# A second buffer for the relu of the last Fourier layer

### What is the reference?

```python
for i in range(4):
    x1 = fourier_layer(h, fw[i])              # rfft2, 12 x 12 modes at both ends mixed, irfft2
    x1 = relu(conv1x1(x1, w1_w[i], w1_b[i]))
    x1 = conv1x1(x1, w2_w[i], w2_b[i])
    h = h + x1
h = conv1x1(relu(conv1x1(h, q1_w, q1_b)), q2_w, q2_b)
h = layernorm(h + attention(h))
h = layernorm(h + experts(h))
```

### Which lines change?

Odd pairs of the last layer put their relu into the first 2,048 elements per partition of `H`, which nothing reads any more after the last `mix`; even pairs keep `R`. The relu of pair `n` then waits for the transpositions of pair `n - 2` instead of pair `n - 1`. Because the buffer depends on the pair's parity, the loops of ScalarE and VectorE take two pairs a round. TensorE's and GpSimd's programs are as before.

```diff
+        def r_last(m):
+            return R[:] if m % 2 == 0 else H[:].rearrange("p k x t i -> p (k x t i)")[:, 0:2048].rearrange("p (i g w x) -> p i g w x", i=2, g=32, w=16)
...
+            def relu_last(n, m):
+                act.wait_ge(pe_b, n + 1)
+                if m:
+                    act.wait_ge(rt_ready, 2 * n - 2)
+                dst = r_last(m).rearrange("p i g w x -> p w (i g) x")
+                for g in range(4):
+                    act.activation(dst[:, 4 * g:4 * g + 4], ps[:, g, :].rearrange("p (w a x) -> p w a x", w=4, x=2), ACT.Relu).then_inc(r_ready, 1)
...
-            with act.Fori(0, BP - 1) as t:
-                n = (L - 1) * BP + t
-                v0_copy(n)
-                zt_last_copy(n + 1)
-                relu(n)
-            n = (L - 1) * BP + BP - 1
+            with act.Fori(0, BP // 2 - 1) as t:
+                for u in range(2):
+                    n = (L - 1) * BP + 2 * t + u
+                    v0_copy(n)
+                    zt_last_copy(n + 1)
+                    relu_last(n, 2 + u)
+            n = (L - 1) * BP + BP - 2
             v0_copy(n)
-            relu(n)
+            zt_last_copy(n + 1)
+            relu_last(n, 2)
+            v0_copy(n + 1)
+            relu_last(n + 1, 3)
...
+            def turn_last(n, m, i):
+                if i == 0:
+                    ve.wait_ge(r_ready, 4 * n + 4)
+                    ve.wait_ge(pe_g, n)
+                ve.transpose(RT[:, i].rearrange("p a b c d -> p (a b c d)"), r_last(m)[:, i].rearrange("p a b c -> p (a b c)")).then_inc(rt_ready, 1)
...
-            turn_r(n, 0)
-            turn_r(n, 1)
-            with ve.Fori(2, BP) as t:
-                n = l * BP + t
-                v1_copy(n)
-                add_g(n - 2, t - 2)
-                turn_r(n - 1, 0)
-                turn_r(n - 1, 1)
+            turn_last(n, 0, 0)
+            turn_last(n, 0, 1)
+            with ve.Fori(1, BP // 2) as t:
+                for u in range(2):
+                    n = l * BP + 2 * t + u
+                    v1_copy(n)
+                    add_g(n - 2, 2 * t + (u - 2))
+                    turn_last(n - 1, u - 1, 0)
+                    turn_last(n - 1, u - 1, 1)
```

More of the change, by code:

```diff
@@ L1042, in _ @@
             v1_copy(n + 1)
-            turn_r(n, 0)
-            turn_r(n, 1)
-            with ve.Fori(2, BP) as t:
-                n = l * BP + t
-                v1_copy(n)
-                add_g(n - 2, t - 2)
-                turn_r(n - 1, 0)
-                turn_r(n - 1, 1)
+            turn_last(n, 0, 0)
[7 more added lines that the diff above has]
+                    turn_last(n - 1, u - 1, 1)
             n = l * BP + BP - 1
             add_g(n - 1, BP - 2)
-            turn_r(n, 0)
-            turn_r(n, 1)
+            turn_last(n, 1, 0)
+            turn_last(n, 1, 1)
             add_g(n, BP - 1)
```

### What does the profiler show before the change?

How to read it: one execution, slowest core, us unless ns; L and a number is a source line. 1 busy time by engine, 2 the same in 40 slices (tenths; PEclk the granted TensorE clock), 3 DMA queues, 4 the chain that set the end, 5 groups by cost and what they waited for, 6 DMA issues and landing times.

```text
span 1259.4 us, 88023 instructions
## 1 busy us (share of the span) xinstructions
PE 1082.2 (86%) x40142; PEld 659.4 (52%) x40142; DVE 891.8 (71%) x1355; ACT 595.6 (47%) x1136; POOL 188.1 (15%) x227
## 2 busy tenths in 40 slices
PE   3879999999689999998689999997699996587895
PEld 2645555555555555554545555554556553254453
DVE  4748888888458888888278888887367775085498
ACT  2435555555245555554245555553477774023252
POOL 0010011111000111110001111110011118630000
PEclk9989999999989999999799999999899998797798
DMA  5000300000002000000003000000026100000001
GB/s 226 2 3 19 131 0 0 0 0 0 5 3 112 37 0 0 0 0 1 5 2 150 0 0 0 0 0 2 5 29 82 23 0 13 1 1 1 1 9 26
DMA packets 41734, 27.93 MB, mean 22 GB/s; under 512 B 39752, under 2 KB 40904, under 8 KB 41160
## 3 DMA queue, kind: packets, MB, share of 16 engines
q1 hardware_dynamic: 41672, 26.97, 7.3%
HBM read 25.92 MB, written 1.05 MB: 21 GB/s over the span
## 4 chain that ended last, share of the span: by engine, by line
PE 59%; ACT 15%; issue 10%; DVE 7%; POOL 4%; DVEq 0%; ACTq 0%; POOLq 0%
ACT R L763 14%; PE ps L466 10%; PE ps L445 9%; PE ps L493 9%; PE ps L477 9%; PE ps L518 4%; PE ps L537 4%; PE ps L505 3%; DVE RT L969 2%; PE ps L429 2%; PE ps L703 2%; PE ps L697 2%; PE ps L722 2%; POOL fws L1301 1%; POOL G L1306 1%
## 5 line engine op out<-in xcount | busy, mean ns | idle before, releaser
L763 ACT ACTIVATE R<-ps 128x512 f32<-128x512 f32 x512 | 271.3, 622 | 208.8 <-PE ps L466 183.4
L969 DVE STREAM_TRANSPOSE RT<-R 128x1024 f32<-128x1024 f32 x256 | 313.4, 1235 | 36.1 <-ACT R L763 22.6
L1257 POOL COPY Zs<-Z 128x288 f32 (+1 forms) x128 | 92.6, 724 | 780.3 <-PE ps L429 722.4
L974 DVE STREAM_TRANSPOSE UT<-ps 128x512 f32<-128x512 f32 x192 | 186.2, 1043 | 0.0
L429 PEld LDWEIGHTS ps<-w1c,Zs 64*32 64x32 f32 x12288 | 132.2, 107 | 99.4 <-issue 98.8
L429 PE MATMUL ps<-w1c,Zs 64*32 64x64 f32 x12288 | 154.3, 229 | 11.6 <-POOL Zs L1257 7.3
L505 PE MATMUL ps<-RT,qs 128*32 128x256 f32 x2048 | 139.7, 388 | 26.9 <-ACT R L763 9.9
L445 PE MATMUL ps<-cs,Zt 64*64 64x64 f32 x8192 | 153.6, 224 | 9.5 <-issue 5.7
L445 PEld LDWEIGHTS ps<-cs,Zt 64*64 64x64 f32 x8192 | 135.6, 137 | 44.8 <-issue 40.0
L466 PE MATMUL ps<-V,cs 25*64 25x512 f32 x2048 | 146.3, 620 | 5.9 <-ACT V L777 1.1
L757 ACT COPY V<-ps 128x512 f32<-128x512 f32 x192 | 105.2, 601 | 76.5 <-PE ps L445 76.5
(11 more groups left out here) (179 smaller groups left out, 918.3 us busy)
## 6 DMA issues: line engine op xcount, KB each, us to landing
fws<-in_fw SPq DMA_DIRECT2D x4, 4608.0 KB, 14.0
fws<-in_x SPq DMA_DIRECT2D x64, 64.0 KB
out<-fws SPq DMA_DIRECT2D x16, 64.0 KB, 2.1
cs<-in_const SPq DMA_DIRECT2D x1, 825.5 KB, 7.7
sm<-in_small SPq DMA_DIRECT2D x1, 435.0 KB, 5.2
fws<-in_ew SPq DMA_DIRECT2D x12, 16.0 KB, 2.1
R<-in_ew SPq DMA_DIRECT2D x1, 192.0 KB, 2.3
pbd<-in_pT SPq DMA_DIRECT2D x4, 0.4 KB
```

What stands on the lines that cost most here:

```text
L763: act.activation(r_part(g), ps[:, g, :].rearrange("p (w a x) -> p w a x", w=4, x=2), ACT.Relu).then_inc(r_ready, 1)
L969: ve.transpose(RT[:, i].rearrange("p a b c d -> p (a b c d)"), R[:, i].rearrange("p a b c -> p (a b c)")).then_inc(rt_ready, 1)
L974: ve.transpose(UT[:, :, 16 * j:16 * j + 16].rearrange("p m c -> p c m"), ps[:, 6 + j, :].rearrange("p (c x) -> p c x", x=32)).then_inc(ut_ ...
L1257: po.tensor_copy(Zs[:, :, :, 0:NKX], Z[:, :, :, bass.ds(t, 1), :].rearrange("p k x a i -> p k (a i) x")).then_inc(zs_ready, 1)
```

### What were the times without the change?

| what | value |
|---|---|
| median of 3 runs | 1265.12 us (1264.03 to 1267.03) |
| profiled execution: its time | 1261.31 us |
| profiled execution: span | 1259.4 us |
| granted TensorE clock, mean | 0.95 |
| TensorE busy | 1082.2 us (86% of the span) |
| VectorE busy | 891.8 us (71%) |
| ScalarE busy | 595.6 us (47%) |
| GpSimd busy | 188.1 us (15%) |

### Faster or slower?

New time over old: 0.9952, so close to no change.

| what | before | after |
|---|---|---|
| median of 20 runs each | 1266.82 us (1261.50 to 1277.82) | 1261.67 us (1255.48 to 1269.24) |
| ratio after / before | | 0.9952, 95% interval 0.993 to 0.9975 |
| profiled execution: time / span | 1261.31 / 1259.4 us | 1262.01 / 1260.2 us |
| TensorE busy | 1082.2 us | 1088.2 us |
| a late round of the last layer | 4.74 us | 4.47 us |

The kernel became faster by 0.5%, about 6.1 us by the ratio (3.2 to 8.9 by its interval); the two medians lie 5.2 us apart. Single runs of one kernel lie up to 16 us apart, so the two profiled spans, which stand the other way round, say nothing; the stage has to be compared inside the traces.

What follows compares the result with a forecast made beforehand. Two nearly equal loops, a three-engine ring and TensorE's work, were taken to pace the last layer. Eighteen rounds at 0.2 us (3.6) plus 0.4 for the rest gave 1265.1 - 4.0 = 1261.1 us, range 1258.5 to 1265.0.

Steps and rivals of the forecast that it cites:

- two loops of nearly equal length: Last layer: a three-engine ring turning in 4.74 us, and TensorE's own work, only a little shorter, were to pace it.
- a ring through the single relu buffer: Last layer: grow, add_g, two transpositions (2.36 us), first relu, next grow; said to turn once in 4.74 us.
- TensorE's own work: Last layer: the second loop, only a little shorter; rows_inv was read as ending 0.26 us before grow starts.
- The main cause of the gain: Last layer: the transposition of pair n - 1 no longer holds back relu n, which leaves the ring.
- TensorE then sets the pace alone: Last layer after the change: VectorE and ScalarE both have room; a round falls from 4.74 to about 4.54 us.
- what was left of the ring: Last layer: the ring without the relu's first quarter (2.12 us for four) and its hand-over, about 4.1 us.
- 0.2 us a round: Last layer: gain in each of eighteen rounds, 3.6 us; the remaining rounds were to give perhaps 0.4 us.
- All of it passes on to the end: After the last modes_w1 GpSimd waits for: its long chain on G ends the stage, moving earlier by 4 us.
- The slower way: ScalarE's and VectorE's two-pair loops cost half a us in each of 15 rounds, ending about 1268.6 us; slower: chance 0.07.

### Why was the prediction right?

- **What bounded the stage: right.** The prediction said that two loops of nearly equal length pace the last layer: a ring through the single relu buffer (the matmuls `grow`, VectorE's transposition, ScalarE's relu, the next `grow`), and TensorE's own work just below it. Both were shown by taking from each alone. With half of `rows_inv`, one of TensorE's four groups of matmuls in a round, left out of the kernel before, the round stayed at 4.73 us (4.74 before); a transposition shorter by 0.53 us brought it to 4.47 us, without any second buffer.
- **The main cause of the gain: right.** The relu of a pair no longer waits for the transposition of the pair just before it. With the buffer, its place in `H` and the two-pair loops all kept and this wait alone put back, the round was 4.74 us and the time 0.9990 of the kernel before (0.9961 to 1.0019); with the change it is 4.47 us and 0.9952 (0.993 to 0.9975). For the round the cause is shown; the two intervals of the time overlap, so the times alone do not show it.
- **TensorE then sets the pace alone: right, with less room than was thought.** In the changed kernel grow has no idle time before it, and with half of rows_inv left out there the round fell further. The prediction put what was left of the ring at about 4.1 us. But the round stopped at about 4.34 us, where a ring holds it that the prediction did not name: `cols_inv`, the first quarter of the relu, grow, `modes_w1`, the next cols_inv.
- **0.2 us a round: too small.** The step that was mis-sized is that 0.05 us of the 0.25 us gap before grow would stay as an ordinary step between two stages; no row was given for it. Nothing of it stayed: grow now starts at 1004.15 us, 0.02 us ahead of the modelled end of rows_inv, and a late round fell by 0.27 us. The prediction let 18 rounds gain 0.2 us each and the others 0.4 us in all. In the traces 16 rounds gained 0.26 us each, 4.2 us together, and the other eleven 0.9 us. Ten of these eleven run while the input streams in, from about 940 to 985 us, where a round is some 4.7 us after as well (grow at 948.66, 953.34 and 958.15 us); why was not tested. Together, 27 rounds became 5.1 us shorter; 4.0 were forecast.
- **All of it passes on to the end: not so in the trace.** The prediction let GpSimd's chain of operations on `G`, the sum for the output, move earlier as it stood. In the profiled execution one of its operations took 7.02 us instead of 5.45, with VectorE's last operation on `G` starting 0.64 us ahead of it; the next one took 0.23 us less, so the chain lost 1.35 us. The two misses nearly cancel, which is luck: 5.1 - 1.35 = 3.8 us by the trace, against 4.0 forecast. The measured 6.1 us (3.2 to 8.9) agree with both, but cannot confirm either; what lies between 3.8 and 6.1 is within the spread of the runs and is not explained.
- **The forecast time: partly luck.** 1261.1 us were forecast and 1261.67 us measured, but from different starts: the forecast took 4.0 us off a median of 3 runs, 1265.1 us, while the median of 20 runs of the kernel before is 1266.82 us.
- **The slower way: did not come.** Two-pair loop bodies were to cost half a us a round. With them and the old wait the round was the 4.74 us of the one-pair loops, so they cost nothing that the round shows.

### What carries over to other kernels?

A wait of 0.86 us on ScalarE was worth only the 0.25 us that TensorE idled behind it: price a freed buffer by the idle time of the engine that takes over the pace, and take the whole gap, since here nothing of it was left between the two groups of matmuls. To find which of two nearly equal loops is the limit, shorten a part of each alone, and look at the distance between two starts of one instruction; here the distance late in the layer was steady to 0.05 us where the times of runs scattered by 16 us. Then follow what moves earlier to the next place where engines meet, for it may start in another order there.

### What did the runs show of the hardware?

VectorE's scalar_tensor_tensor and GpSimd's tensor_scalar, both on SBUF operands, did not overlap freely in any of the six traces, and the order of their starts decided who paid. Where GpSimd's started first it took 5.44 or 5.45 us and VectorE's grew from 2.35 us to between 3.27 us (the changed kernel with the old wait put back) and 5.37 us (the changed kernel with half of rows_inv). Where VectorE's started first or at the same time, its time was 2.35 us and GpSimd's grew: 7.02 us after the change, 7.58 us with the shortened transposition, whose rows are these:

```profile
1051.21 7.58 POOL L1308 TENSOR_SCALAR fws<-fws,comp 128x2048 f32<-128x2048 f32 x1
...
1051.21 2.35 DVE L1070 SCALAR_TENSOR_TENSOR G<-fws,comp,G 128x2048 f32<-128x2048 f32 x1
```

The Trainium skill, page "SBUF — State Buffer", section "SBUF: two separate sides", says that a VectorE operation with two SBUF inputs and a GpSimd operation that reads SBUF share a pair of ports as an exclusive lock, which whoever starts first keeps for the whole instruction. The traces agree on who waits, but not on how long GpSimd's recorded span keeps VectorE out: in the kernel before VectorE's operation ended at 1064.71 us, 0.41 us after GpSimd's recorded end at 1064.30 us, though where it started first it took 2.35 us. Most of its work must have fallen inside GpSimd's recorded span.
